# Feed-forward by inner and output tiles, masks and attention projections moved between blocks

**Profiler page.** One profiled execution on the slowest core, in us unless ns is written; L12 is line 12 of the kernel. 1 busy time (PEld: TensorE's weight loads), 2 busy tenths in 40 slices (PEclk: granted clock), 3 DMA queues, 4 the chain that ended last, 5 costly groups with the idle time before them and its releaser, 6 DMA issues. The chain is left out here.

```text
span 498.4 us, 9819 instructions; the slowest of 8 cores (491.0 to 498.4 us)
## 1 busy us (share of the span) xinstructions
PE 449.8 (90%) x3788; PEld 395.5 (79%) x3788; DVE 358.0 (72%) x737; ACT 276.5 (55%) x474; POOL 167.6 (34%) x271
## 2 busy tenths in 40 slices
PE   5994999999999997999899884999999999899994
PEld 5792777888788776798888883889988899888983
DVE  5464989999999974956356876467865778568783
ACT  3333988898889785636064651344444545445550
POOL 3011041110111100320001754326783178813886
PEclk9697899999999998999999996999999999999999
DMA  6289801101119101000076421300000000000001
GB/s 165 79 180 193 176 34 43 45 2 44 45 31 277 44 3 33 0 2 0 1 211 266 128 104 35 94 1 1 0 1 1 2 1 1 0 1 3 21 23 42
DMA packets 17966, 29.08 MB, mean 58 GB/s; under 512 B 3448, under 2 KB 13056, under 8 KB 17920
## 3 DMA queue, kind: packets, MB, share of 16 engines
q1 hardware_dynamic: 17904, 28.46, 20.8%
q10 hardware_dynamic: 16, 0.00, 0.0%
HBM read 21.11 MB, written 1.05 MB: 44 GB/s over the span
## 5 line engine op out<-in xcount | busy, mean ns | idle before, releaser
L1507 DVE CUSTOM_DVE_ANT_0 heads_score<-heads_ps_s,bias_bias 128x1024 f32<-128x1024 f32 x64 | 77.8, 1217 | 13.0 <-PE heads_ps_s L1406 13.0
L1348 ACT ACTIVATE heads_prob<-heads_score,heads_row_min 128x1024 f32<-128x1024 f32 x64 | 73.5, 1149 | 18.2 <-DVE heads_row_min L1507 16.5
L1432 PEld LDWEIGHTS heads_ps_t<-ident,heads_prob 128*128 128x128 f32 x512 | 59.1, 142 | 22.0 <-ACT heads_prob L1348 9.5
L1432 PE MATMUL heads_ps_t<-ident,heads_prob 128*128 128x128 f32 x512 | 69.3, 278 | 6.4 <-ACT heads_probT L1354 2.5
L374 PE MATMUL att_ps_o<-att_v_hi,att_prob_hi 128*128 128x258 f32 x192 | 56.4, 294 | 3.8 <-DVE att_y L552 2.1
L344 ACT ACTIVATE att_prob<-att_ps_t 128x512 f32<-128x512 f32 x48 | 26.1, 596 | 56.0 <-PE att_ps_t L446 55.8
L931 POOL TENSOR_TENSOR bias_bias<-bias_bias,bias_edges 128x1024 f32<-128x1024 f32 x8 | 19.1, 2385 | 105.5 <-DVE bias_bias L917 105.5
L375 PE MATMUL att_ps_o<-att_v_lo,att_prob_hi 128*128 128x258 f32 x192 | 54.3, 283 | 0.0
L275 POOL TENSOR_TENSOR att_prob_lo<-att_prob,att_prob_hi 128x256 fp32r<-128x256 f32 x48 | 34.8, 747 | 57.6 <-ACT att_prob_hi L349 57.6
L376 PE MATMUL att_ps_o<-att_v_hi,att_prob_lo 128*128 128x258 f32 x192 | 54.2, 282 | 0.0
L1406 PE MATMUL heads_ps_s<-k_stack,q_stack 96*128 96x512 f32 x128 | 46.8, 449 | 6.3 <-PEq L954 5.9
(11 more groups left out here) (318 smaller groups left out, 1157.3 us busy)
## 6 DMA issues: line engine op xcount, KB each, us to landing
bias_bias<-adj SPq DMA_DIRECT2D x8, 512.0 KB, 3.3
dir_adj_sb<-adj_turned SPq DMA_DIRECT2D x8, 512.0 KB, 4.8
mask<-adj SPq DMA_DIRECT2D x4, 1024.0 KB, 7.1
k_stack<-mask SPq DMA_DIRECT2D x6, 512.0 KB, 8.3
q_stack<-mask SPq DMA_DIRECT2D x6, 384.0 KB, 7.5
mask<-L_gnn_w SPq DMA_DIRECT2D x2, 1024.0 KB, 9.8
x_a<-x SPq DMA_DIRECT2D x4, 256.0 KB, 5.3
out<-x_a SPq DMA_DIRECT2D x8, 128.0 KB, 1.7
```

What stands on the lines that cost most here:

```text
L1348: act.activation(prob[n % 2][:], score[n % 3][:], ACT.Exp, bias=row_min[n % 3][:], scale=-1.0, accum_out=sums[g % 3][:, h:h + 1]).then_inc ...
L1432: mm = pe.transpose(bank("turn", n, k)[:, c * P:(c + 1) * P], prob[n % 2][:, at:at + P], ident[:])
L1507: dve.tensor_tensor_reduce(score[n % 3][:], ps_s[n % 2][:], bias.bias[g % 2][:], 1.0, 3.0e38, ALU.add, ALU.min, row_min[n % 3][:]).then_in ...
```

**Timings so far.**

- median of 3 runs: 500.86 us (500.42 to 501.47)
- profiled execution: own time, span: 500.16 us, 498.4 us
- TensorE, VectorE, ScalarE, GpSimd busy: 449.8, 358.0, 276.5, 167.6 us
- projection, first to last product: 1.6 to 40.1 us
- heads, first to last product: 46.0 to 192.0 us
- feed-forward, first turn to last addition: 193.3 to 247.6 us
- first attention product: 307.0 us

**Task.**

```python
# layer 0: eight heads, then a feed-forward
nx = ln(x, ln1_g, ln1_b)
q, k, v = nx @ wq + bq, nx @ wk + bk, nx @ wv + bv            # 8 heads of 32
bias = where(adj > 0, 0.1 * adj * adj, -inf)
x1 = x + softmax(q @ k.T / sqrt(32) + bias) @ v @ wo + bo
x = x1 + gelu(ln(x1, ln2_g, ln2_b) @ w1 + b1) @ w2 + b2      # 256 -> 1024 -> 256
# layer 1: direction
d = [(adj == j + 1) / (sum(adj == j + 1) + 1e-13) @ x for j in (0, 1)]
x = ln(x + relu(concat(d) @ W + b), gamma, beta)
# layer 2, and layer 3 twice: masked attention over all 256 (128) dimensions
w = softmax(where(adj == 0, -inf, q @ k.T * scale))
x = ln(x + w @ v @ Wo + bo, gamma, beta)
```

**Change tried.** Feed-forward: all inner tiles of both halves come first (the gelu outputs and turned inputs of both halves are kept), then all output tiles. The normalised tiles of the second half are made half by ScalarE (after its tile 3) and half by VectorE (after its tile 4), turned after tile 5, and split after tile 6; the split of w2 moves into the second half's inner tiles. Masks 0 to 5 are loaded in this block and made during the second half's outputs; masks 6 and 7 in the direction's projections. The direction block projects Q0, Q1 and V0 of the first attention layer after its own work, and attention no longer does. In the projection block VectorE normalises half of the tiles, four of eight filler products go, and the second bias tile is made in the heads' block.

```diff
+EARLY_MASKS = 6
+MASKS_AT = (8, 10)
+PROJECTED_BEFORE = [("Q", 0, 0), ("Q", 0, 1), ("V", 0)]
 # attention_layers
-    order[0] = order[0][TURNED_BEFORE // 2:]
+    order[0] = [f for f in order[0] if f not in PROJECTED_BEFORE and f not in [("X", i) for i in range(TURNED_BEFORE // 2)]]
 # direction_layer, tensor
             turn_next(NEXT - 1)
+            for n in range(NP + NEXT, NP + NEXT + len(PROJECTED_BEFORE)):
+                project_next(n)
 # direction_layer, vector
                 low(n)
+                if n in MASKS_AT:
+                    dve.wait_ge(mask_in, 16)
+                    make_mask(dve, mask, EARLY_MASKS + MASKS_AT.index(n)).then_inc(mask_made, 1)
...
-                make_mask(t)
                 finish(t)
...
             dve.scalar_tensor_tensor(x_new[:, T - 1, :], y[:], ln_c[:, 1:2], beta_row[:], ALU.mult, ALU.add).then_inc(new_done, 1)
+            for n in range(NP + NEXT, NP + NEXT + len(PROJECTED_BEFORE)):
+                low(n)
 # heads_project, gpsimd; heads_attend, gpsimd, scalar, vector
-            for g in range(2):
-                bias.make_bias(pool, g)
+            bias.make_bias(pool, 0)
...
+            bias.make_bias(pool, 1)
...
-                if h in (1, 2) and 1 <= g < T - 1:
+                if h in (1, 2) and g < T - 1:
                     bias.make_edges(act, g + 1, h - 1)
 # heads_project, tensor
-                            keep_busy(8)
+                            keep_busy(4)
 # mlp_layer, scalar
-            act.activation(w2_hi[:], w2_raw, ACT.Identity).then_inc(w2_high, 1)
...
-                if c + 1 < NC:
-                    act.wait_ge(rstd_done, c + 1)
-                    for t in range(CT):
-                        act.activation(z[:, t, :], ...).then_inc(z_done, 1)
-                    split_high(c + 1)
+                    if c + 1 < NC and f == 3:
+                        act.wait_ge(rstd_done, c + 1)
+                        for t in range(CT // 2):
+                            act.activation(z[:, t, :], ...).then_inc(z_done_a, 1)
+                    if c + 1 < NC and f == 6:
+                        split_high(c + 1)
+                    if c == NC - 1 and f in (1, 3):
+                        k = f // 2
+                        act.activation(w2_hi[:, w2_half[k], :], w2_raw[:, w2_half[k], :], ACT.Identity).then_inc(w2_high, 1)
 # mlp_layer, tensor
                     mm.then_inc(h_full, 1)
-                if c == 0:
-                    pe.wait_ge(w2_split, 1)
+                    if f == 5 and c + 1 < NC:
+                        turn(c + 1)
+            pe.wait_ge(w2_split, 2)
+            for c in range(NC):
                 for t in range(CT):
-                    if t == 1 and c + 1 < NC:
-                        turn(c + 1)
 # mlp_layer, vector
+                    if not last and f == 4:
+                        dve.wait_ge(rstd_done, c + 1)
+                        for t in range(CT // 2, CT):
+                            dve.tensor_scalar(z[:, t, :], ..., ALU.mult, ALU.add).then_inc(z_done_d, 1)
+                    if not last and f == 6:
+                        split_low(c + 1)
+                    if last and f in (2, 4):
+                        k = f // 2 - 1
+                        dve.wait_ge(w2_high, k + 1)
+                        dve.tensor_tensor(w2_lo[:, w2_half[k], :], ..., ALU.subtract).then_inc(w2_split, 1)
...
+                    if last and 2 * t < EARLY_MASKS:
+                        dve.wait_ge(mask_in[t], 16)
+                        for m in (2 * t, 2 * t + 1):
+                            make_mask(dve, preload.mask, m).then_inc(mask_made, 1)
```

More of the change, by code:

```diff
@@ L603, with make_mask, direction_layer @@
 TINY = 1.0e-13
+EARLY_MASKS = 6
+def make_mask(dve, mask, t):
+    return dve.tensor_scalar(mask[:, t, :], mask[:, t, :].bitcast(I32), 0.0, -BIG, ALU.is_equal, ALU.mult)
 KINDS_AT = (7, 9)
-def direction_layer(nc, tag, consts, nextT, x_tok, x_new, adj, mask, adjT, w_parts, bias, gamma, beta, N):
+MASKS_AT = (8, 10)
+PROJECTED_BEFORE = [("Q", 0, 0), ("Q", 0, 1), ("V", 0)]
+def direction_layer(nc, tag, consts, nextT, nextQ, nextV, following, x_tok, x_new, adj, mask, adjT, w_parts, bias, gamma, beta, N):
     T = N // P
@@ L651, in direction_layer @@
         adj_in = [sem(f"adj_in{j}") for j in range(2)]
-        mask_in = [sem(f"mask_in{j}") for j in range(T // 2)]
+        mask_in = sem("mask_in")
         adj_t = adj[0].rearrange("(t p) m -> p t m", p=P)
@@ L661, in parts_of @@
                 return ps.rearrange("p (j n) -> p j n", j=2), y_hi[:, n - XB, :, 0:D], y_lo[:, n - XB, :, 0:D]
+            if n >= NP + NEXT:
+                kind, j = PROJECTED_BEFORE[n - NP - NEXT][0], PROJECTED_BEFORE[n - NP - NEXT][-1]
+                if kind == "Q":
+                    return ps, nextQ[0][:, j, 0:HALF], nextQ[1][:, j, 0:HALF]
+                return ps.rearrange("p (t n) -> p t n", n=D), nextV[0][:, 2 * j:2 * j + 2, 0:D], nextV[1][:, 2 * j:2 * j + 2, 0:D]
             (hi, lo), i = ((xT_hi, xT_lo), n) if n < XB else (nextT, n - NP)
@@ L686, in _ @@
                 load_adj(t + 2)
-                if t % 2 == 0:
-                    load_mask(t // 2 + 1)
         @block.gpsimd
@@ L747, in _ @@
             normalise(T - 2)
-            high(NP + NEXT - 1)
+            for n in range(NP + NEXT - 1, NP + NEXT + len(PROJECTED_BEFORE)):
+                high(n)
         @block.tensor
@@ L769, in turn_next, with project_next @@
                 turn(NP + i, x_new, i)
+            def project_next(n):
+                kind, j = PROJECTED_BEFORE[n - NP - NEXT][0], PROJECTED_BEFORE[n - NP - NEXT][-1]
+                pe.wait_ge(proj_lo, max(n - RING + 1, NP + 2))
+                (hi, lo), ps = nextT, ring[n % RING]
+                if kind == "Q":
+                    ws = slice(j * P, (j + 1) * P)
+                    for c in range(DC):
+                        mm = three(ps[:], following.wq[0][:, c, ws], following.wq[1][:, c, ws], hi[:, c, 0:HALF], lo[:, c, 0:HALF], c, DC - 1)
+                else:
+                    for r in range(2):
+                        ts = slice((2 * j + r) * P, (2 * j + r + 1) * P)
+                        for c in range(DC):
+                            mm = three(ps[:, r * D:(r + 1) * D], hi[:, c, ts], lo[:, c, ts], following.wv[0][:, c, :], following.wv[1][:, c, :],
+                                       c, DC - 1)
+                mm.then_inc(proj_full, 1)
             def aggregate(t):
@@ L979, in heads_project @@
         names = ("vec_in bv_in ready vec_turned col_made gain_made wide_made shift_qk shift_v by_dim_made sum_made ordered qk_bias_made v_bias_made "
-                 "w_scaled w_high w_split full high low stat_part stats_done rstd_part rstd_done z_done")
+                 "w_scaled w_high w_split full high low stat_part stats_done rstd_part rstd_done z_done_a z_done_d")
         (vec_in, bv_in, ready, vec_turned, col_made, gain_made, wide_made, shift_qk, shift_v, by_dim_made, sum_made, ordered, qk_bias_made, v_bias_made,
-         w_scaled, w_high, w_split, full, high, low, stat_part, stats_done, rstd_part, rstd_done, z_done) = (sem(n) for n in names.split())
+         w_scaled, w_high, w_split, full, high, low, stat_part, stats_done, rstd_part, rstd_done, z_done_a, z_done_d) = (sem(n) for n in names.split())
         x_loaded = [sem(f"x_loaded{j}") for j in range(XQ)]
@@ L1047, in normalise @@
                 act.wait_ge(rstd_done, j + 1)
-                for t in range(j * HT, (j + 1) * HT):
+                for t in range(j * HT, j * HT + HT // 2):
                     act.activation(z[:, t, :], x_tok[:, t, :], ACT.Identity, bias=ln_c[:, 2, t:t + 1],
-                                   scale=ln_c[:, 1, t:t + 1]).then_inc(z_done, 1)
+                                   scale=ln_c[:, 1, t:t + 1]).then_inc(z_done_a, 1)
             normalise(0)
@@ L1070, in _ @@
                                    bias=qk_bias[:, int(kind == "K"), m:m + 1]).then_inc(high, 1)
-                if tile in (("Q", 1, 0), ("Q", 1, 1)):
+                if tile == ("Q", 1, 0):
                     for part in range(2):
-                        bias.make_edges(act, tile[2], part)
+                        bias.make_edges(act, 0, part)
         @block.tensor
@@ L1118, in _ @@
                 if kind == "X":
-                    pe.wait_ge(z_done, 2 * tile[1] + 2)
+                    pe.wait_ge((z_done_a, z_done_d)[tile[1] % 2], HT // 2 * (tile[1] // 2 + 1))
                     for c in range(DC):
@@ L1173, in statistics, with normalise @@
                     dve.bn_aggr(mean_var[:, t, :], stats[:, t, :]).then_inc(stats_done, 1)
+            def normalise(j):
+                dve.wait_ge(rstd_done, j + 1)
+                for t in range(j * HT + HT // 2, (j + 1) * HT):
+                    dve.tensor_scalar(z[:, t, :], x_tok[:, t, :], ln_c[:, 1, t:t + 1], ln_c[:, 2, t:t + 1], ALU.mult, ALU.add)\
+                       .then_inc(z_done_d, 1)
             def high_weights(i):
@@ L1204, in _ @@
```

(86 more changed lines are left out.)

26 lines of the change are left out of this document (9 added, 17 removed).

**Predicted.** TensorE was taken to bound most of the kernel (90% busy). Heads -3.4, feed-forward +7.5, masks -1.6 and projected tiles -3.9 summed to -1.4 us: 499.5 us, range 494.5 to 505.

**Outcome.** About level: a run takes 0.5% more time than it did.

The changed kernel takes 502.33 us (median of 9 runs, lowest 500.72) against 500.86 us: ratio 1.005, 95% interval 1.0027 to 1.0074. By this ratio it is slower, by about 2.5 us; the two medians lie 1.5 us apart.

What follows compares the result with a forecast made beforehand.

Steps and rivals of the forecast that it cites:

- The wait at the turn and the one after it: Feed-forward, second half: TensorE waits 5 us at the turn and 3.3 us before the first inner tile; 0.8 us lost before.
- The feed-forward's term of +7.5 us: Feed-forward: both chains now stand between inner tiles, each behind a gelu, so waiting adds 7.5 us.
- costing 3 us or more: 503 us: Slower case: TensorE's granted clock falls after the new feed-forward waits, costing 3 us or more; slower given chance 0.40.
- The start of the heads: Before the heads' first scores, TensorE idles 5.86 us; bias and normalisation moves, less bias work in the heads, give -3.4 us.
- The second bias out of the projection block: GpSimd's second bias closes the projection block; made in the next block, it frees about 3.4 us.
- The earlier normalisation: Projection block: earlier normalisation with fewer fillers gives some 0.7 us.
- Masks and projections: Direction block: masks leaving VectorE free 1.6 us; three projected tiles filling 6.05 us of idling before attention give -3.9 us.

**Why the prediction was wrong.**

**The main cause.** The kernel became 2.5 us slower because the feed-forward's new order cost more than all other moves gained. With the old order alone put back, all other moves kept, the kernel took 490.74 us instead of 502.33; with the new order alone, in the kernel before, 511.40 instead of 500.86. In the changed kernel the feed-forward grew from 55.9 to 69.7 us on the median core, by waits of TensorE of 4.68 and 3.06 us and by half clock behind them. The old order had the first half's output tiles, 2.8 to 2.9 us each, to hide the second half's turn and split behind; the new one has only inner tiles of 1.4 us there, and each of those chains also stands behind a gelu.

**The wait at the turn and the one after it: right.** The prediction put 5 us of waiting ahead of the turn of the second half and 3.3 us ahead of its first inner tile. The trace shows 4.68 and 3.06 us, ending when VectorE's normalised tiles and VectorE's last low part were there. With those two chains moved ahead of one gelu each, the waits fell to 2.24 and 1.62 us and the kernel to 495.95 us.

**The feed-forward's term of +7.5 us: mis-sized, and this is the step that failed.** It was made up of waiting alone (5 + 3.3 us, less 0.8 us lost before) and put the clock behind the waits at nothing. The fall of the clock behind them stood only as the way in which the kernel could end slower ("costing 3 us or more: 503 us"), not in the sum, though the trace before showed half clock after 5.86 and 6.05 us of idling. Measured: the granted clock was 0.74, 0.71 and 0.63 in the stretches 205 to 211, 211 to 219 and 219 to 227 us of the slowest core, products took 0.63 us instead of 0.40, and the stage grew by 13.8 us. With the two waits filled by transposes that nothing reads, the clock stayed at 1.00 in all three, the waits stayed, and the stage took 64.7 us: so of the 13.8 us, 5.0 us were the clock behind the waits and 8.8 us the waits and what else changed. Part of the 8.8 us went with half clock too, at the block's start: on the two cores of that run on which the clock at the block's start was low for as short a time as before, the stage took 63.7 and 63.8 us, which leaves some 7.8 us for the waiting, close to the 7.5 us forecast. The 5.0 us are more than the 1.4 us of gain that was forecast; with them in the sum, the forecast would have been 499.5 + 5.0 = 504.5 us.

The two levels are 2.4 and 1.2 GHz, so the three clock figures mean (6 x 0.26 + 8 x 0.29 + 8 x 0.37) / 0.5 = 13.7 us at the lower one. The Trainium skill, page "TensorE: Matmul & The Clock Gate", section "HAM oscillation — how this bites in real kernels", prices a throttled stretch at half its length. By that page the estimate would be 6.8 us; the run with the filled waits measured 5.0 us, so the trace agrees with the rule as an upper bound here. Part of the 13.7 us was waiting, which a faster clock does not shorten, and with the products at full clock TensorE waited for longer (8.5 us in place of 7.7 us).

**The start of the heads: the right cause, too large a gain.** The second bias out of the projection block was to give 3.4 us; the idle time ahead of the first scores did fall from 5.86 to 2.47 us on the profiled cores, 3.4 us. The earlier normalisation was to give 0.7 us more and gave nothing on the median core: the first K tile's second product began at 14.1 us instead of 13.6 (medians of the cores), with TensorE idle for 2.00 us ahead of that tile in the profiled one, until VectorE had the low part of the turned tokens. Taking over half of the normalisation goes with a later start of VectorE's statistics of the second half (10.4 us instead of 9.4, medians), which now run just ahead of that part; no run put this move back alone. In all, the heads began 2.5 us sooner, where 4.1 us were forecast; from there to the feed-forward the kernel now takes 0.9 us more (148.3 instead of 147.4 us; forecast 0.7), so that 1.8 to 1.9 us were left of 3.4.

**Masks and projections: right in kind, a little low.** They were to give 1.6 and 3.9 us. From the first turn of the direction block to the first scores of attention the median core went from 69.4 us to 62.8 us, so that 6.7 us were gained where 5.5 us were forecast. With the three tiles put back into attention the kernel took 4.1 us more, so those were worth 4.1 us, and by difference the masks some 2.3 us. The tiles also kept TensorE at work until 2.69 us before attention, and on five of eight cores no half clock followed, where before all eight had it there.

**The sum.** Forecast: -3.4 + 7.5 - 1.6 - 3.9 = -1.4 us. Measured on the median core: -1.9 + 13.8 - 6.7 - 0.3 (first scores to the end) = +4.9 us, as much as its span grew. The time is that of the slowest core and rose by 2.5 us in the timed runs and by 3.2 us in the profiled spans, less than the median core's. In the profiled runs the slowest core of the kernel before was late from the start: its heads began at 46.0 us, 3.3 us after the median core's, while after the change the slowest core's began at 40.4 us, 0.2 us after the median. Why it was late was not tried. That the forecast time of 499.5 us lies only 2.8 us from the measured 502.33 us is therefore partly luck: the median core lost twice as much as the timed runs show.

**What to carry to other kernels.**

Before work is reordered, list what the old order hid: a chain through three engines that costs nothing behind an output tile of 2.9 us becomes a wait when only short tiles are left, and it grows by each step that is queued ahead of it on its own engine. A possible fall of the clock behind a new wait of TensorE belongs in the sum itself; here the clock behind the two waits was over a third of the price (5.0 of 13.8 us). A change of several moves can hide a good one: without the new order the rest of this change gains 10 us (490.74 us).

**What the runs showed that was not expected.**

- The clock fell after a wait as short as 2.24 us (products of 0.63 us behind it), while a wait of 3.50 us in the kernel before with the new order alone left it at full (products of 0.39 to 0.40 us behind it). The length of the wait alone does not tell whether it falls.
- The changed kernel's cores differed: on six of eight both waits were followed by half clock, on one the second for a shorter time, on one only the first. That last core, with a second wait of 3.46 us, had a span of 492.9 us where the others had 497.8 to 501.6. With the new order alone in the kernel before, the clock fell after both waits on three cores only, and the stage took 65.9 instead of 69.7 us.
- Transposes of the identity into a PSUM bank not yet in use, put into both waits, kept the clock at 1.00 through 8.5 us in which TensorE had nothing else to do, and made the kernel 3.1 us faster than without them.
